# Where the second FFN's down products take their expert weights from

## The edit

TensorE loads the expert's number into a register of its own ahead of each down product and reads the 128 x 256 down weights straight out of w_all. VectorE no longer copies; it loads the number ahead of the bias addition and reads the bias out of w_all. The semaphore down_kept goes. TensorE waits for the experts' weights and the expert numbers before turn 0, and for the second half's numbers at turn 47's down product; GpSimd, which overwrites w_all at the end, waits for the last bias addition.

```diff
         def down(n):
             m, at = n % 2, n % ROUND
-            pe.wait_ge(sem.down_kept, n + 1)
+            if n == HALF_TURNS:
+                pe.wait_ge(first.slots_ready, 2)
+            expert = pe.value_load(expert_at(n), min_val=0, max_val=E - 1)
             pe.wait_ge(sem.prod_done, n + 1)
             if n >= 2:
                 pe.wait_ge(sem.y_ready, n - 1)
             else:
                 pe.wait_ge(sem.z_added, 2 * SHARED_FIRST)
-            pe.matmul(bank[4 + m][:, 0:D], prod_t[:, at, :], w_down[:, at, 0:D], start=True, stop=True).then_inc(sem.y_done, 1)
-
+            pe.matmul(bank[4 + m][:, 0:D], prod_t[:, at, :], w_all[:, bass.ds(expert, 1), UP:UP + D].rearrange("p o f -> p (o f)"),
+                      start=True, stop=True).then_inc(sem.y_done, 1)
+
+        pe.wait_ge(sem.experts_loaded, 16 * 6)
+        pe.wait_ge(first.slots_ready, 1)
         for n in range(TURNS + 3):
...
-        pool.wait_ge(sem.down_kept, TURNS)
+        pool.wait_ge(sem.y_ready, TURNS)
...
-        def take_weights(n):
-            expert = dve.value_load(expert_at(n), min_val=0, max_val=E - 1)
-            if n >= ROUND:
-                dve.wait_ge(sem.y_ready, n - ROUND + 1)
-            dve.tensor_copy(w_down[:, n % ROUND, :], w_all[:, bass.ds(expert, 1), UP:].rearrange("p o f -> p (o f)")).then_inc(sem.down_kept, 1)
-
         def add_down_bias(n):
             at = n % ROUND
+            expert = dve.value_load(expert_at(n), min_val=0, max_val=E - 1)
             dve.wait_ge(sem.y_done, n + 1)
-            dve.wait_ge(sem.down_kept, n + 1)
             if n >= ROUND:
                 dve.wait_ge(row_stored[at], 16 * (n // ROUND))
-            dve.tensor_tensor(y_rows[:, at, :], bank[4 + n % 2][:, 0:D], w_down[:, at, D:], ALU.add).then_inc(sem.y_ready, 1)
+            dve.tensor_tensor(y_rows[:, at, :], bank[4 + n % 2][:, 0:D], w_all[:, bass.ds(expert, 1), UP + D:].rearrange("p o f -> p (o f)"),
+                              ALU.add).then_inc(sem.y_ready, 1)
...
-            if n < TURNS:
-                take_weights(n)
```

More of the change, by code:

```diff
@@ L2299, in ffn_by_halves @@
                      "up_ready silu_ready prod_ready down_ready z_added "
-                     "rows_turned rows_kept up_kept down_kept up_done gated_ready prod_done y_done y_ready first_added combined out_stored")
+                     "rows_turned rows_kept up_kept up_done gated_ready prod_done y_done y_ready first_added combined out_stored")
     row_loaded = ring_semaphores(nc, f"{tag}_row_loaded", ROWS + LENT)
```

## What the kernel has to compute

```python
def _L0_ffn_ref(x, ...):                       # D = 256, E = 16, TOPK = 2, INTER = 128
    weights, idx = _gate(xf, gate_w, gate_b)
    combine = (one_hot(idx, E) * weights[..., None]).sum(1)
    h1 = jnp.einsum('td,edi->tei', xf, We1) + be1
    h3 = jnp.einsum('td,edi->tei', xf, We3) + be3
    h = jax.nn.silu(h1) * h3
    yo = jnp.einsum('tei,eid->ted', h, We2) + be2
    y = jnp.einsum('te,ted->td', combine, yo)
    z = jax.nn.silu(xf @ ws1 + bs1) * (xf @ ws3 + bs3) @ ws2 + bs2
    return (y + z).reshape(shape)

x = x + 0.5 * ffn(layernorm(x))
x = x + attention(layernorm(x))
x = x + 0.5 * ffn(layernorm(x))
```

## The kernel as it stood

| | before |
|---|---|
| median of 3 runs | 1149.94 us (1148.79 to 1150.99) |
| the profiled execution, time / span | 1148.11 / 1146.4 us |
| TensorE busy | 1028.5 us (90%) |
| VectorE busy | 772.9 us (67%) |
| ScalarE busy | 871.3 us (76%) |
| VectorE's copies of down weights in the second FFN (L2656) | 41.6 us, 94 of 443 ns |
| TensorE's down products in the second FFN (L2457) | 188 pieces of 381 ns, 94 products |

### Profiler output for the unedited kernel

One profiled execution on the slowest core, in us unless ns is written; L12 is line 12 of the kernel. 1 busy time (PEld: TensorE's weight loads), 2 busy tenths in 40 slices (PEclk: granted clock), 3 DMA queues, 4 the chain that ended last, 5 costly groups with the idle time before them and its releaser, 6 DMA issues.

```text
span 1146.4 us, 23653 instructions
## 1 busy us (share of the span) xinstructions
PE 1028.5 (90%) x7546; PEld 558.4 (49%) x7549; DVE 772.9 (67%) x1565; ACT 871.3 (76%) x1251; POOL 461.9 (40%) x671
## 2 busy tenths in 40 slices
PE   8998999989787787989889998989899988999996
PEld 4456999946554122222122222322224568998854
DVE  6898788768996514544255547467768678678866
ACT  4326777746887999999999999999997236777710
POOL 1003666467730424421222223431413345677755
PEclk8999999999999899999999999999999999999998
DMA  8911555445766121020201022120101944566554
GB/s 288 276 57 51 172 166 169 151 132 174 226 195 207 48 71 56 10 62 10 65 10 54 18 70 79 33 71 19 48 1 38 308 147 150 163 188 180 175 177 152
DMA packets 125717, 133.79 MB, mean 117 GB/s; under 512 B 13224, under 2 KB 111888, under 8 KB 125616
## 3 DMA queue, kind: packets, MB, share of 16 engines
q1 hardware_dynamic: 109056, 90.95, 25.0%
q0 software_dynamic: 14448, 39.47, 12.4%
q10 hardware_dynamic: 2112, 2.10, 0.5%
HBM read 80.43 MB, written 52.04 MB: 116 GB/s over the span
## 4 chain that ended last, share of the span: by engine, by line
PE 26%; ACT 26%; issue 15%; DVE 10%; DVEq 1%; POOL 1%; DMA 1%; ACTq 0%; POOLq 0%
ACT wide L2073 23%; PE banks L2445 6%; PE banks L1957 5%; PE banks L2370 4%; PE banks L2457 3%; PE banks L2379 2%; PE banks L1931 2%; DVE x_res L1628 1%; PE banks L2433 1%; PE banks L1453 1%; DVE wide L1677 1%; DVEq L2653 1%; PE banks L1456 1%; PE banks L1971 1%; DVE attn_lines_parts L190 1%
## 5 line engine op out<-in xcount | busy, mean ns | idle before, releaser
L2073 ACT ACTIVATE wide<-banks 128x1536 f32<-128x1536 f32 (+1 forms) x384 | 492.3, 1491 | 4.2 <-PE banks L1931 3.3
L1957 PE MATMUL banks<-wide,attn_attend_v_now 128*32 128x512 f32 (+3 forms) x2560 | 288.7, 542 | 2.4 <-POOL wide L2083 2.4
L2083 POOL TENSOR_SCALAR_AFFINE_SELECT wide<-wide 128x256 f32<-128x256 f32 (+1 forms) x320 | 116.3, 394 | 387.7 <-ACT wide L2073 385.3
L1931 PE MATMUL banks<-attn_attend_q_now,attn_attend_k_now 32*128 32x512 f16 (+3 forms) x1280 | 150.7, 355 | 56.9 <-ACT wide L2073 53.8
L1931 PEld LDWEIGHTS banks<-attn_attend_q_now,attn_attend_k_now 32*128 32x128 f16 x1280 | 38.7, 91 | 292.5 <-ACT wide L2073 248.3
L668 POOL DMA_INDIRECT f_region<-xn_rows,f_token_of x79 | 78.9, 999 | 124.7 <-DVE f_token_of L899 82.7
L2128 DVE COPY sums<-banks 128x512 f32<-128x512 f32 x32 | 22.1, 691 | 134.3 <-PE banks L1957 134.1
L2445 PE MATMUL banks<-f_xnt 128*128 128x128 f32 x752 | 101.4, 278 | 10.1 <-DVE f_more L2671 7.2
L2133 DVE RECIPROCAL below<-below 128x512 f32<-128x512 f32 x32 | 107.3, 3353 | 1.1
L2445 PEld LDWEIGHTS banks<-f_xnt 128*128 128x128 f32 x752 | 91.3, 191 | 15.1 <-ACT f_xnt L2523 8.8
L2553 POOL DMA_INDIRECT last_rows_in<-xn_rows,f_spare x72 | 70.2, 975 | 66.9 <-DVE f_stage L2614 23.6
(11 more groups left out here) (368 smaller groups left out, 1811.5 us busy)
## 6 DMA issues: line engine op xcount, KB each, us to landing
y_half<-f_xnt SPq DMA_DIRECT2D x94, 128.0 KB
y_slots<-wide SPq DMA_DIRECT2D x79, 128.0 KB, 1.7
attn_v<-f_more SPq DMA_DIRECT2D x32, 256.0 KB
attn_attend_v_now<-attn_v SPq DMA_DIRECT2D x32, 256.0 KB, 3.1
x_res<-L_attn_x SPq DMA_DIRECT2D x8, 512.0 KB, 7.4
xn_rows<-f_w_all SPq DMA_DIRECT2D x8, 512.0 KB, 5.4
attn_q<-attn_lines_q_out SPq DMA_DIRECT2D x8, 512.0 KB, 3.4
attn_k<-attn_lines_k_out SPq DMA_DIRECT2D x8, 512.0 KB, 3.9
```

The costliest lines, as they stand in the source:

```text
L1931: last = pe.matmul(score[i % SLOTS][:, j, column:column + columns(u)], k_now[rows, kt * P:(kt + 1) * P], q_now[rows, qc * QW + c0:(qc + 1) ...
L1957: last = pe.matmul(out_bank[qc][rows, c0:QW], v_now[:, kt, rows], probs[:, place, column:column + columns(u)], start=(kt == 0), stop=(u == ...
L2073: act.activation(probs_flat[:, at:at + width_of[i]], score_flat[i % SLOTS][:, 0:width_of[i]], ACT.Exp, scale=SCALE).then_inc(sem.exp_done, 1)
L2083: pool.affine_select(out=part, in_=part, compare_op=ALU.is_ge, fill=0.0, base=0, pattern=[[0, part.shape[1]], [1, P]], channel_multiplier= ...
```

## A guess before measuring

The prediction took TensorE to bound the second FFN's expert turns. From 1149.9 us it took off 5 for VectorE's copies and added 2 for TensorE's load: 1147 us, range 1139 to 1161.

## Timing with the edit

The kernel needs nearly the same time, 0.31% less.

The kernel with the change takes 1146.46 us (median of 20 runs, 1143.7 to 1149.5) against 1150.11 us for the kernel before (20 runs, 1148.19 to 1152.67). The ratio is 0.9969, 95% interval 0.9961 to 0.9977: 3.65 us or 0.31% faster. The profiled execution took 1146.05 us with a span of 1144.3 us (before: 1148.11 and 1146.4).

What follows compares the result with a forecast made beforehand.

Steps and rivals of the forecast that it cites:

- TensorE is the bound, and VectorE's copies are mostly off the path: Second FFN's expert turns: TensorE busy 39.76 of 40.00 us; of 41 us of VectorE copies removed, most is off the path.
- The gain on VectorE: Turns stretched by marking or combining: dropping VectorE's copy gives back 4 to 6 us of 7.2 us idle before up products.
- the step that took them for all that lay on the path: Expert turns: only the 7.2 us of waits before the up products lie on the path, so hardly more than 6 us returns.
- The cost of TensorE's load: Register load between up and down products, 0.55 to 0.9 us each: costs 0 to 5 us over 94 turns, 2 in the sum.
- just hidden: TensorE's sequencer has 1.11 us for 16 instructions (0.3 us) and the load (0.55 to 0.9 us), or leaves 0.05 us a turn.
- The sum: Whole kernel: 1149.9 us less 5 for VectorE's copies plus 2 for TensorE's load gives 1147 us.
- A step that failed: Expert turns: VectorE's register load, moved ahead of the bias addition, stays hidden behind the products, so no cost was forecast.

## Afterwards

### Why the prediction was right

**The main cause.** The kernel is 3.65 us faster because VectorE has less to do ahead of its products in the turns in which it also does the routing of the second half or combines finished tiles, and TensorE waits less for it there. It is mostly the copies: with an unread copy put back in those turns alone (57 of 94) the kernel took 1153.6 us, 1.0034 of the kernel before instead of 0.9969, while 37 copies put back in the other turns cost about 0.2 us in the trace. TensorE's waits for VectorE's product ahead of the up products fell from 7.2 to 2.7 us. A part comes from VectorE's register load, which now stands three turns later: in the first turns, where the change gains 2.56 us, the copies put back cost only 0.85 us. How much the load's move is worth by itself was not measured.

**TensorE is the bound, and VectorE's copies are mostly off the path: right.** Where VectorE has only the turn's own steps, TensorE is busy for 34.00 of 34.00 us before and after. Of 35.1 us less VectorE work a tenth was gained.

**The gain on VectorE, forecast at 4 to 6 us, most likely 5: right in kind, somewhat small.** With TensorE's half of the change alone (TensorE loads and reads w_all, VectorE still copies) the kernel ran at 1.0023 of before; with the whole change at 0.9969. VectorE's half is thus worth 0.54%, 6.2 us, give or take 1.6. Only the waits for VectorE that the profile names were forecast to come back, and of those 7.2 us 4.5 went. So the step that took them for all that lay on the path was not quite right. A part of the rest is in turns where no wait for VectorE is written down: with the whole change but no register load on TensorE, down products 24 to 60 took 55.81 us against 56.86 before. There ScalarE's own register loads ran long in the kernel before. They are (shortest, median, longest in ns, 1000 to 1034 us), in the kernel before, with TensorE's half alone, and after:

```profile
L2520 ACTq TENSOR_LOAD <-f_spare x22: 278/424/760, 1000.1 to 1033.3; - x22
...
L2525 ACTq TENSOR_LOAD <-f_spare x22: 288/506/778, 999.4 to 1033.3; - x22
...
L2525 ACTq TENSOR_LOAD <-f_spare x22: 275/280/283, 1000.4 to 1033.7; - x22
```

They are long where VectorE's load has its old place and short where it has the new one. It isn't the copies, as these could be put back there at almost no cost. That the long loads made TensorE's turns longer, and that VectorE's load made them long, fits these rows but wasn't tried by itself.

**The cost of TensorE's load, forecast at 0 to 5 us, most likely 2: right, somewhat small too.** It measured 3.0 us by leaving the load out of the changed kernel (0.9943 against 0.9969) and 2.6 us by adding TensorE's half to the kernel before (1.0023), each give or take 1 to 2 us. It is 0.03 us a turn, of a load that occupies TensorE's issuing for about 0.7 us. The forecast called it "just hidden", and it is, in most turns. It is seen where the load itself runs long: its first step takes 299 to 762 ns between 1000 and 1034 us, and a down product that came late stood behind one of 737 ns.

**The sum.** Forecast -5 + 2 = -3, 1147 us; measured -6.2 + 2.6 = -3.6 (both from the same comparison, so their sum is the whole change by construction), 1146.46 us. Both terms were too small by about a fifth and the errors cancelled in part: that the total came so near is in part luck.

**A step that failed.** The prediction took VectorE's register load, now ahead of the bias addition, to stay hidden behind the products. In the last turns it doesn't. VectorE's end of the turns after the change:

```profile
1088.05 0.69 PE L2459 MATMUL banks<-last_w_all,f_more 128*128 x2 [0.37 <-DVE f_more L2671]
1088.31 0.48 DVE L2679 SCALAR_TENSOR_TENSOR x_res<-f_stage,weight,x_res 128x256 f32<-128x256 f32 x1
1089.36 0.42 DVE L2663 TENSOR_TENSOR f_xnt<-banks,last_w_all 128x256 f32<-128x256 f32 x1 [0.57 <-PE banks L2459]
1089.84 0.35 DVE L2671 SCALAR_TENSOR_TENSOR f_more<-banks,f_xnt 128x128 f32<-128x128 f32 x1
...
1090.34 0.69 PE L2459 MATMUL banks<-last_w_all,f_more 128*128 x2 [1.60 <-DVE f_more L2671]
```

The last down product starts 2.29 us after the one before it (before the change 1.50), since it needs a product that VectorE issues behind the bias addition, and that starts only at 1089.36, 0.57 us after the combine's end. In the kernel before the last three turns had no register load on VectorE at all. That is 0.8 us given back in this pair of traces. With TensorE's half of the change alone, and VectorE's load in its old place, the same step took 1.48 us, so it comes with VectorE's half; but no run isolated the load. Over the last two steps together it is 2.40 us before, 3.35 after, and 2.63 with the whole change but no load on TensorE, so the size is anything from 0.2 to 1 us.

### What to carry to other kernels

Freeing an engine that isn't the bound pays only in the stages where the bound engine is seen to wait for it: sum those waits (here 7.2 us, where 6.2 were gained) and not the freed work (35 us). A register load put into the bound engine's stream costs what its queue can't cover, so reckon the issuing of a whole turn, loads and instructions, against the turn's length: here one load all but fitted into 1.55 us (3.0 us in all) and a second cost 28.5 us, nearly ten times the first. And look at the loads' own rows, their shortest and longest, on every engine that makes them: here they took between 0.3 and 0.8 us. Whether a load is better placed where the engine still has work queued than at the drain of the pipeline was not tried.

### What the hardware showed that I had not expected

- A late issue on TensorE needn't show as idle time. With one register load a turn hardly any wait is reported for it, only down pieces of 394 ns on average instead of 382, with the operand's load and the product starting at the same time; with two loads the mean is 432 ns and 8.5 us of idle ahead of the down pieces are put down to issue:

```profile
L2460 PE MATMUL banks<-last_w_all,f_more 128*128 x188 | 65.8, 432 | 15.2 <-issue 8.5
```

- The same register load took from 0.30 to 0.76 us on TensorE in one stretch of 34 us, and ScalarE's from 0.28 to 0.76 us or from 0.275 to 0.283 us, depending on where VectorE's load stood.
- A second register load in the same place cost 28.5 us (one run) where the first cost 3.0. TensorE issues ahead of the work that it is doing: two loads of about 0.7 us each a turn showed only 0.36 us over the 1.55 us of a turn without any. The Trainium skill, page "TensorE: Matmul & The Clock Gate", section "Architectural detail: the array is 16× 32×32, not 1× 128×128", gives TensorE a queue 64 deep; the traces agree in that a load is hidden behind up products that were issued before it, but no run here shows the depth.
